# Causal self-attention of the second layer: 32-row score matmuls, tiles picked by TensorE, three heads ahead

### What is the reference?

```
def _L1_attn_ref(x, w_qkv, w_out, b_out):
    qkv = jnp.einsum('btd,de->bte', x, w_qkv).reshape(B, T, 3, h, Hd)
    q, k, v = ...                                   # (b, h, t, Hd), h = 16, Hd = 8
    logits = jnp.einsum('bhqd,bhkd->bhqk', q, k) * scale
    mask = jnp.tril(jnp.ones((T, T), dtype=x.dtype))
    logits = logits + (1.0 - mask)[None, None, :, :] * big_neg
    attn = jax.nn.softmax(logits, axis=-1)
    out = jnp.einsum('bhqk,bhkd->bhqd', attn, v)
    return jnp.einsum('btd,de->bte', out.transpose(...).reshape(B, T, D), w_out) + b_out
...
x = x + _L1_attn_ref(_layernorm(x, axis=-1), L1_attn_w_qkv, L1_attn_w_out, L1_attn_b_out)
```

### What does the change do?

A head's scores contract over its own 32 rows of queries and keys, so that one query tile a group takes the place of four padded ones, and the clearing of those (8 memsets) goes. TensorE picks the query tiles: four matmuls of the normed tiles with an identity scaled by the factors, which VectorE makes a stage sooner, take the place of two transposes of picked tiles. GpSimd picks the tiles of the residual. The padded tile of values is cleared in the first cross-attention. Ten transposes whose output isn't used run on TensorE before the stage's own. Scores run three heads ahead, with four buffers of probabilities. Keys of the first group are prepared ahead of its queries, keys of group 1 ahead of the first transposes, and keys of groups 2 and 3 directly after their queries.

```diff
@@ class Attention1Constants
+        self.pick_rows = sb("pick_rows", [P, NQ, 2, P])
+        self.vpad = sb("vpad", [P, NT, H1, 32])
...
     def count(self, pool):
...
+        pool.memset(self.vpad[:].rearrange("p t h e -> p (t h e)"), 0.0)
...
+        v.wait_ge(self.picked, NQ)
+        for i in range(NQ):
+            for n in range(2):
+                v.tensor_scalar(self.pick_rows[:, i, n, :], k.ident[:], self.pick[:, i, n:n + 1], None, ALU.mult)
...
+def keep_warm(k, pe, bank, times):
+
+    for _ in range(times):
+        pe.transpose(k.ps[:, bank, 0:P], k.ident[:], k.ident[:])
@@ stage_attention_1
-    AHEAD = 2
-    RPROB = 3
+    AHEAD = 3
+    RPROB = 4
...
-        vpad = sb("vpad", [P, NT, H1, 32])
...
-        qz = [[sb(f"qz{r}{j}", [P, SQ], F32R) for j in range(4)] for r in range(2)]
+        qs = [sb(f"qs{r}", [P, SQ], F32R) for r in range(2)]
...
         def with_keys(h):
 
-            g = h // 4 + 1
-            return g if h >= 0 and h % 4 == 0 and g < G else None
+            g = h // 4 + 2
+            return g if h % 4 == 3 and g < G else None
...
             def _(pool):
+                step = chain(pool, s["xq_step"])
                 layernorm_pool(k, pool, LN_ATTENTION1)
-                for r in range(2):
-                    for j in range(4):
-                        pool.memset(qz[r][j][:].bitcast(F32), 0.0).then_inc(s["q_zero"], 1)
-                pool.memset(vpad[:].rearrange("p t h e -> p (t h e)"), 0.0).then_inc(s["vpad_zero"], 1)
+
+                pool.wait_ge(k.z_ready, tiles_to(LN_ATTENTION1))
+                for i, (even, odd) in enumerate((FIRST, SECOND)):
+                    pool.tensor_scalar(k.xq[:, i, :], k.x[:, even, :], pick[:, i, 0:1], 0.0, ALU.mult, ALU.add)
+                    last = pool.tensor_scalar(k.zq[:, i, :], k.x[:, odd, :], pick[:, i, 1:2], 0.0, ALU.mult, ALU.add)
+                step(last)
+                step(pool.tensor_tensor(k.xq[:], k.xq[:], k.zq[:], ALU.add))
+                pool.tensor_tensor(k.xq[:], k.xq[:], k.bo1[:].unsqueeze(1).to_broadcast([P, NQ, P]), ALU.add).then_inc(s["xq_ready"], 1)
...
             def _(v):
                 layernorm_vector(k, v, LN_ATTENTION1, k.x)
-                v.wait_ge(k.z_ready, tiles_to(LN_ATTENTION1))
-
-                step = chain(v, s["picked"])
-                for src, dst in ((k.z, k.zq), (k.x, k.xq)):
-                    for i, (even, odd) in enumerate((FIRST, SECOND)):
-                        last = v.tensor_scalar(dst[:, i, :], src[:, even, :], pick[:, i, 0:1], None, ALU.mult)
-                    step(last)
-                    for i, (even, odd) in enumerate((FIRST, SECOND)):
-                        last = v.scalar_tensor_tensor(dst[:, i, :], src[:, odd, :], pick[:, i, 1:2], dst[:, i, :], ALU.mult, ALU.add)
-                    if src is k.z:
-                        last.then_inc(s["zq_picked"], 1)
-                step(last)
-                v.tensor_tensor(k.xq[:], k.xq[:], k.bo1[:].unsqueeze(1).to_broadcast([P, NQ, P]), ALU.add)
-                v.wait_ge(s["q_zero"], 8)
-
-                def prepare_q(g, j):
-                    r, rows = g % 2, slice(32 * j, 32 * j + 32)
-                    if j == 0:
-                        v.wait_ge(s["qhi_ready"], g + 1)
-                    last = v.scalar_tensor_tensor(qz[r][j][rows, :], qhi[rows, :].bitcast(F32), sel[0][rows, 0:1],
-                                                  ps[rows, TB, 0:SQ], ALU.mult, ALU.add)
-                    if j == 3:
-                        last.then_inc(s["qk_ready"], 1)
+                v.wait_ge(s["zqTr"], 1)
+                v.tensor_copy(zqT[:], ps[:, TB, 0:SQ]).then_inc(s["zqT_out"], 1)
+
+                def prepare_q(g):
+                    v.wait_ge(s["qhi_ready"], g + 1)
+                    v.scalar_tensor_tensor(qs[g % 2][:], qhi[:].bitcast(F32), sel[0][:, 0:1], ps[:, TB, 0:SQ], ALU.mult,
+                                           ALU.add).then_inc(s["qk_ready"], 1)
...
-                for j in range(4):
-                    prepare_q(0, j)
                 prepare_k(0)
+                prepare_q(0)
                 for h in range(AHEAD):
                     for i in range(NQ):
                         score(h, i)
-                invert(0)
-                for j in range(4):
-                    prepare_q(1, j)
+                    if h == 1:
+                        invert(0)
+                prepare_q(1)
+                prepare_k(1)
...
             @block.scalar
...
-                act.wait_ge(s["zqTr"], 1)
-                act.activation(zqT[:], ps[:, TB, 0:SQ], ACT.Copy).then_inc(s["zqT_out"], 1)
+                prepare_k(0)
                 prepare_q(0)
-                prepare_k(0)
...
                 for h in range(AHEAD):
                     for i in range(NQ):
                         exp(h, i)
-                    if h == 0:
-                        prepare_q(1)
+                prepare_q(1)
+                prepare_k(1)
...
@@ TensorE
                 def score(h, i):
                     r, j, u = h // 4 % 2, h % 4, h * NQ + i
+                    rows = slice(32 * j, 32 * j + 32)
...
-                    pe.matmul(ps[:, SB + u % SCORES, 0:KEYS[i]], qz[r][j][:, i * P:(i + 1) * P], ks[r][:, 0:KEYS[i]],
+                    pe.matmul(ps[:, SB + u % SCORES, 0:KEYS[i]], qs[r][rows, i * P:(i + 1) * P], ks[r][rows, 0:KEYS[i]],
                               start=True, stop=True).then_inc(s["score"], 1)
...
+                pe.wait_ge(k.x_done, tiles_added(LN_ATTENTION1))
+                keep_warm(k, pe, PB, 10)
                 for t in range(NT):
                     last = transpose_normed(k, pe, LN_ATTENTION1, t, ps[:, OB, t * P:(t + 1) * P])
                 last.then_inc(s["zTr"], 1)
-                pe.wait_ge(s["zq_picked"], 1)
-                for t in range(NQ):
-                    last = pe.transpose(ps[:, TB, t * P:(t + 1) * P], k.zq[:, t, :], k.ident[:])
+                for i, (even, odd) in enumerate((FIRST, SECOND)):
+                    for n, t in enumerate((even, odd)):
+                        last = pe.matmul(ps[:, TB, i * P:(i + 1) * P], k.z[:, t, :], pick_rows[:, i, n, :], start=(n == 0), stop=(n == 1))
                 last.then_inc(s["zqTr"], 1)
                 pe.wait_ge(s["zT_out"], 1)
+                prepare(0, 1)
                 pe.wait_ge(s["zqT_out"], 1)
                 prepare(0, 0)
-                prepare(0, 1)
...
                 for h in range(AHEAD):
                     for i in range(NQ):
                         score(h, i)
                 prepare(1, 0)
+                prepare(1, 1)
                 pe.wait_ge(s["v_out"], 1)
```

More of the change, by code:

```diff
@@ L155, in __init__ @@
         self.pick = sb("pick", [P, NQ, 2])
+        self.pick_rows = sb("pick_rows", [P, NQ, 2, P])
+        self.vpad = sb("vpad", [P, NT, H1, 32])
         self.wstack = [sb(f"wstack{n}", [P, H1 // 4, 4, 4, HD1]) for n in "qk"]
-        self.counted, self.selected = k.sem("a1_counted"), k.sem("a1_selected")
+        self.counted, self.selected, self.picked = k.sem("a1_counted"), k.sem("a1_selected"), k.sem("a1_picked")
     def count(self, pool):
@@ L169, in make @@
             v.tensor_scalar(self.pick[:, i, 0:1], k.position[:, i:i + 1], float(max(even, odd) * P), None, is_even)
-            v.tensor_scalar(self.pick[:, i, 1:2], k.position[:, i:i + 1], float(max(even, odd) * P), None, is_odd)
+            v.tensor_scalar(self.pick[:, i, 1:2], k.position[:, i:i + 1], float(max(even, odd) * P), None, is_odd).then_inc(self.picked, 1)
         v.wait_ge(self.counted, 2)
@@ L1645, in stage_attention_1 @@
     k.dense = DenseWeights(k)
-    sel, mask, pick, wstack = k.constants1.sel, k.constants1.mask, k.constants1.pick, k.constants1.wstack
+    constants = k.constants1
+    sel, mask, pick, pick_rows, wstack, vpad = (constants.sel, constants.mask, constants.pick, constants.pick_rows, constants.wstack,
+                                                constants.vpad)
     with ExitStack() as ctx:
@@ L1664, in stage_attention_1 @@
         early = sb("early", [P, 1])
-        names = ("vpad_zero q_zero picked zq_picked zTr zqTr zT_out zqT_out q_done k_done qhi_ready khi_ready qk_ready v_done "
+        names = ("xq_step xq_ready zTr zqTr zT_out zqT_out q_done k_done qhi_ready khi_ready qk_ready v_done "
                  "v_out score tile_scored exp_done rs_ready prob_ready ptr pt_a pt_v pv o_out y_done")
@@ L1774, in _ @@
                             invert(h + 1)
[L1775 to L1781, removed]
+                    if with_queries(h):
+                        prepare_q(with_queries(h))
+                    evacuate(h)
+                    if with_keys(h):
+                        prepare_k(with_keys(h))
+                v.wait_ge(s["xq_ready"], 1)
                 add_tiles(k, v, LN_CROSS1, k.xq, lambda t: v.wait_ge(s["y_done"], t + 1), lambda t: ps[:, SB + t, 0:P], 1)
@@ L1817, in _ @@
                 act.activation(zT[:], k.bank(OB), ACT.Copy).then_inc(s["zT_out"], 1)
```

(9 more changed lines are left out.)

### What did one profiled run look like?

The page is one execution under the profiler, slowest core; times in us unless marked ns, Lnnn a source line. Parts: engine busy times, 40 slices in busy tenths (PEclk is TensorE's granted clock), DMA queues, the critical chain, the costliest instruction groups (busy, mean ns, idle before and its releaser), DMA issues.

```text
span 443.5 us, 6401 instructions; the slowest of 8 cores (436.1 to 443.5 us)
## 1 busy us (share of the span) xinstructions
PE 353.1 (80%) x2115; PEld 253.0 (57%) x2115; DVE 294.0 (66%) x685; ACT 274.0 (62%) x544; POOL 250.7 (57%) x293
## 2 busy tenths in 40 slices
PE   0398688999879577797999999998728677577896
PEld 0277575666546345574677777775415455345785
DVE  6667867777632396666655556659487886464796
ACT  3377577777732153589788888876215788345572
POOL 3588467667540432245877787769742445394063
PEclk9998969999989798599999999999956999989699
DMA  7430000000000001143332233110060000000000
GB/s 167 90 76 2 1 0 1 2 0 2 1 1 1 1 0 57 39 122 92 96 96 65 79 95 97 47 47 25 0 254 31 1 1 2 0 0 1 2 2 13
DMA packets 28578, 17.86 MB, mean 40 GB/s; under 512 B 3640, under 2 KB 27648, under 8 KB 28544
## 3 DMA queue, kind: packets, MB, share of 16 engines
q1 hardware_dynamic: 28544, 17.44, 14.0%
HBM read 17.30 MB, written 0.13 MB: 39 GB/s over the span
## 4 chain that ended last, share of the span: by engine, by line
PE 52%; DVE 18%; POOL 13%; issue 8%; ACT 6%; DMA 1%; POOLq 0%; DVEq 0%; ACTq 0%
PE ps L278 10%; PE ps L280 9%; PE ps L279 9%; PE ps L966 4%; PE ps L939 4%; DVE ln_out L345 4%; POOL f_hl L1441 3%; PE ps L949 3%; POOL f_wl L1436 3%; POOL a_prob L1704 2%; POOL f_wl L217 2%; PE ps L903 2%; DVE f_val L2116 2%; PE ps L1877 1%; POOL ln_rstd L352 1%
## 5 line engine op out<-in xcount | busy, mean ns | idle before, releaser
L1436 POOL TENSOR_TENSOR f_wl<-f_raw,f_wh 128x1024 fp32r<-128x1024 f32 (+1 forms) x25 | 53.5, 2141 | 17.2 <-ACT f_wh L1525 17.2
L1441 POOL TENSOR_TENSOR f_hl<-f_hid,f_hh 128x1024 fp32r<-128x1024 f32 x20 | 49.1, 2453 | 21.6 <-ACT f_hh L1532 21.5
L1557 ACT ACTIVATE f_act_h<-ps 128x512 f32<-128x512 f32 x80 | 47.2, 607 | 18.9 <-PE ps L280 18.6
L1572 DVE TENSOR_TENSOR f_hid<-f_act_h,ps 128x1024 f32<-128x1024 f32 x40 | 47.0, 1216 | 11.2 <-PE ps L1470 11.2
L547 POOL TENSOR_SCALAR a_prob<-a_prob,a_rsum 128x130 f32<-128x130 f32 (+1 forms) x64 | 33.6, 542 | 32.4 <-DVE a_rsum L809 32.4
L1576 DVE TENSOR_TENSOR f_hl<-f_hid,f_hh 128x1024 fp32r<-128x1024 f32 x20 | 29.5, 1474 | 32.6 <-ACT f_hh L1532 32.6
L278 PE MATMUL ps<-f_xh,f_wh 128*128 128x512 f32 (+1 forms) x112 | 44.4, 396 | 3.0 <-POOL f_wl L1436 2.6
L1532 ACT ACTIVATE f_hh<-f_hid 128x1024 fp32r<-128x1024 f32 x40 | 42.7, 1067 | 5.5 <-DVE f_hid L1572 5.3
L279 PE MATMUL ps<-f_xh,f_wl 128*128 128x512 f32 (+1 forms) x112 | 41.8, 374 | 0.0
L280 PE MATMUL ps<-f_xl,f_wh 128*128 128x512 f32 (+1 forms) x112 | 41.6, 371 | 0.0
L662 ACT ACTIVATE a_prob<-a_prob,a_nmax 128x130 f32<-128x130 f32 (+3 forms) x64 | 35.4, 555 | 7.9 <-DVE a_nmax L797 7.9
(11 more groups left out here) (354 smaller groups left out, 978.4 us busy)
## 6 DMA issues: line engine op xcount, KB each, us to landing
f_raw<-in_expert_gates SPq DMA_DIRECT2D x20, 256.0 KB, 3.0
f_raw<-in_expert_downs SPq DMA_DIRECT2D x20, 256.0 KB, 3.3
f_dense<-in_dense_pairs SPq DMA_DIRECT2D x4, 768.0 KB, 7.7
a_qn<-in_L_attn_w_q SPq DMA_DIRECT2D x1, 512.0 KB, 5.3
a_kn<-in_L_attn_w_kv SPq DMA_DIRECT2D x1, 512.0 KB, 8.2
a_vv<-in_L_attn_w_kv SPq DMA_DIRECT2D x1, 512.0 KB, 9.1
a_vv<-in_L_attn_w_out SPq DMA_DIRECT2D x1, 512.0 KB, 4.9
x_resid<-in_x SPq DMA_DIRECT2D x1, 256.0 KB, 3.6
```

Of the source, the lines that this page charges most:

```text
L1436: pool.tensor_tensor(wl[n % WR][:, cols, :], raw[n % WR][:, cols, :], wh[n % WR][:, cols, :].bitcast(F32), ALU.subtract).then_inc(s["low_o ...
L1441: pool.tensor_tensor(hl[u % (R // 2)][:], hid[u % (R // 2)][:], hh[u % (R // 2)][:].bitcast(F32), ALU.subtract).then_inc(s["hl_odd"], 1)
L1557: act.activation(act_h[w % RA // 2][:, w % 2, :], k.bank(HB[w % len(HB)]), ACT.Silu).then_inc(s["act_done"], 1)
L1572: v.tensor_tensor(hid[u % (R // 2)][:], act_h[u % (RA // 2)][:], ps[:, first:first + 2, :], ALU.mult).then_inc(s["hid_done"], 1)
```

### How long did it take before?

| what | value |
|---|---|
| median of 3 runs | 444.92 us (442.78 to 445.27) |
| the profiled execution | 444.7 us, span of its slowest core (core 2) 443.5 us |
| spans of the eight cores | 436.1 to 443.5 us |
| mean granted clock of TensorE | 0.927 (core 2) to 0.945 (core 0) |
| busy share of TensorE, VectorE, ScalarE, GpSimd | 80%, 66%, 62%, 57% |
| last addition to the residual before the stage begins, and layer norm's factor | 322.80 us, 323.94 to 324.96 us |
| first score matmul | 336.35 us |
| last transposes of probabilities end | 378.48 us |
| first addition to the residual by the stage | 383.17 us |

### Faster or slower?

Run time went up by 3.4%.

The changed kernel takes 458.9 us (median of 6 runs, 457.35 to 460.5) against 444.8 us for the kernel before: a ratio of 1.0341 with a 95% interval of 1.0313 to 1.0369. The profiled execution took 457.35 us, and the span of its slowest core (core 4) is 456.1 us. Some executions of any of these kernels have one die at a lower granted clock throughout and take longer; the ratios leave them out, the medians and ranges do not. Mean granted clocks went from 0.927 to 0.945 down to 0.874 to 0.921.

The account below looks back on a forecast made before the run. It took VectorE's layer norm to bound the start and late work for the next head the loop, with no engine full. Savings of 3.1 + 2.0 + 4.2 less 1.2 made 8.1 us, so 436.8 us, 8 in 10 between 432.5 and 440.5.

Parts of the forecast that it names:

- 2.2 us a head: Loop of 16 heads: from 2.48 us a head towards ScalarE's 1.95 us, with a third head ahead; 4.2 us less.
- The way to the other side: Loop: quarter-row scores or start stalls bring the clock to 0.50, TensorE bounds, about 450 us; any slower outcome 0.03.
- The layer norm without memsets beside it: Stage start: four VectorE subtractions, 4.39 us beside GpSimd's tile clearing, should end after some 1.3 us; 3.1 us less.
- The additions to the first cross-attention: First cross-attention: a memset and four scalings fall where GpSimd and VectorE were taken to have room; no time charged.
- The rest of the start: Subtractions' end to first score, 7.0 us: tile picking, transposes, copy and padded queries leave, four small matmuls enter; 2 us less.
- The wait of the first transposes behind the keys of group 1: Loop start: first transposes stand behind group 1's keys, themselves behind three heads of exponentials; 1.2 us back.
- The loop: Heads follow each other every 2.48 us; one full-height query piece and a third head ahead save 15 x 0.28 = 4.2 us.

### Why was the prediction wrong?

**The main cause.** The forecast was 436.8 us. The kernel went from 444.8 to 458.9 us because its score matmuls contract over 32 rows and stand between transposes over 128 rows. Each change between the two costs TensorE about 0.25 us at 1.2 GHz, four a head, so a head takes 2.90 us of TensorE instead of 1.92; and in this mix the clock, once it has fallen at the start of the loop, stays at 1.2 GHz for 27 to 58 us. With the scores put back to 128 rows and all else of the change kept, the kernel took 441.4 us (its scores sum the four heads of a group, so it gives a time and not the result). With the 32-row scores alone in the kernel before, it took 457.2 us. With the same 32-row scores, but the two of a head issued together, so that there are two changes a head, it took 442.5 us and 2.40 us a head. The trace shows what is held up: behind transposes a 32-row score's load of the stationary operand starts only as they end (336.72 against 336.79 us), a 128-row one's 0.4 us earlier (342.25 against 342.67 us). The Trainium skill, page "TensorEngine Tiling (Array Packing)", section "Key Properties", says that changing the tiling mode drains TensorE; the traces agree, and 0.25 us a change at 1.2 GHz is the price they show.

**The changes and the low clock together.** At 2.4 GHz a head with 32-row scores takes about 1.7 us of TensorE (0.31 + 0.59 + 0.43 + 0.37 on core 3 at 358 to 361 us). Once in four heads TensorE also prepares queries (0.43 us) and keys (1.14) and multiplies with the values (1.44). By these numbers four heads need an estimated 9.8 us of it, less than the 10.6 us that four heads took in the kernel before: there the changes are hidden. At 1.2 GHz queries, keys and values take 0.85 + 2.08 + 2.72 = 5.65 us. Four heads with 32-row scores need 4 x 2.90 + 5.65 = 17.25 us of TensorE there, and took 17.8. Full-height scores would need an estimated 4 x 1.92 + 5.65 = 13.3 us at this clock, still more than 10.6. So at the low clock TensorE bounds the loop in either form, and the changes add 3.9 us to every four heads. No run shows that estimate over four heads: with full-height scores the clock came back after 6.5 to 10.5 us.

**The step that failed.** The prediction put the cost of 32-row score matmuls on TensorE at nothing. It had no term for TensorE in the loop, took ScalarE, at 1.95 us a head, for what a head comes near to, and so came to 2.2 us a head, where GpSimd's multiplications show 57.4/15 = 3.8 us. The way to the other side that it named, a granted clock of 0.50 in the loop with TensorE as the bound and about 450 us, is what happened, in kind; it gave 3 chances in 100 to any slower outcome and missed the price of the changes, which makes the low clock dearer. Rows of the trace before could have raised that chance: on five cores the clock had already fallen for some 3.5 us in the early loop.

**The clock.** The Trainium skill, page "TensorE: Matmul & The Clock Gate", sections "What's actually happening" and "Why this matters for your kernels", ties TensorE's clock to how busy it has been and advises to leave no long idle gaps. With full-height scores the traces agree: with a wait of 2.7 us ahead of the keys of group 1 (the second four heads) the granted clock fell on all eight cores, and with these keys moved behind the first transposes it fell on none. With 32-row scores that was not enough, and the measurement decides: the keys moved in the same way, it fell on all eight cores at 329 to 332 us, and in the changed kernel the profile has TensorE busy 10.00 of 10.00 us from 350 to 360 us at a granted clock of 0.50. Busy time there includes what the changes cost. The two kernels with the keys moved differ, up to the fall, in the rows of their scores and so also in the changes between 32 and 128 rows; which of the two takes the clock they don't show. How the loss divides between the changes and the rows is not settled either: full-height scores with a short 32-row matmul ahead of each had a head of 3.15 us, but got the clock back after 20.5 us at the latest, and took 450.1 us, about half of the way, with 4 us of uncertainty.

**What was right.** The layer norm without memsets beside it was put at 3.1 us less, and the four subtractions went from 4.39 to 1.12 us. The additions to the first cross-attention were taken as free: that stage, from its first addition to the variance, took 28.9 us before and 28.7 after.

**What was mis-sized.** The rest of the start, from the end of the subtractions to the first score, was put at 2 us less and went from 7.0 to 4.1 us: 2.8 us less. The wait of the first transposes behind the keys of group 1 was put at 1.2 us. With full-height scores the time from the first score to the first transposes went from 4.0 to 6.8 us: 2.8 us. The loop was to save 4.2 us; from the first to the last transposes, with full-height scores, it went from 38.2 to 37.7 us. Part of the reason is that the keys of a group now wait for its queries in one bank and stand in ScalarE's way: with the keys prepared where they had been, it went to 36.7 us. That kernel, with full-height scores, took 437.9 us. It comes close to the 436.8 us that was forecast for the whole change, but by other terms than the forecast's: the start gave more and the loop less. So without the 32-row scores the rest of the change is worth 2.9 us as written and 6.8 us with the keys moved, in kernels whose scores are those of no single head; full-height scores of one head would need the padded queries back, and no run shows what that would leave. Of the kernels that compute the reference's result, the fastest is the one with the two scores of a head together, 442.5 us against 444.3 for the kernel before, run beside it.

### What carries over to other kernels?

A matmul over fewer rows isn't free on TensorE when it alternates with work over all rows: count the changes, put alike work together, or keep the zero padding. When a change makes a matmul smaller, work out what TensorE needs for a whole round of the loop at 1.2 GHz too, not only at the clock of the trace before, and compare it with the time of the round: here four heads took 10.6 us, and at the low clock TensorE alone needed 17.25 us for them. A granted clock that falls and recovers in the profile before, as on five cores here, is a reason to give the low clock more than a small chance.

### What was not expected of the hardware?

- A change between 32-row and 128-row matmuls took about 0.25 us at 1.2 GHz: (2.90 - 1.92)/4 with four changes, (2.90 - 2.40)/2 with two taken away.
- A 32-row score's load of the stationary operand did not start before the 128-row transposes ahead of it ended (336.72 against 336.79 us); a 128-row one's started 0.4 us earlier (342.25 against 342.67 us).
- TensorE stayed at a granted clock of 0.50 for up to 58 us while the profile showed it busy 9.4 to 10 of 10 us from 340 us on; with the same order of work and no wait ahead of the keys, 128-row scores kept 1.00 where 32-row scores lost it, on all eight cores.
- In the changed kernel, which has ten unused transposes and an earlier first matmul in this stage, the clock came back at 322.5 to 325.5 us on seven of the eight cores, before the first score; before the change it came back between 329 and 337 us. No run leaves the transposes out alone.
